# Whole fp32 similarities and projection in a criss-cross attention kernel, row similarities placed between projection units

**Trace summary.** The page is one execution under the profiler, slowest core; times in us unless marked ns, Lnnn a source line. Parts: engine busy times, 40 slices in busy tenths (PEclk is TensorE's granted clock), DMA queues, the critical chain, the costliest instruction groups (busy, mean ns, idle before and its releaser), DMA issues.

```text
span 3102.8 us, 66640 instructions
## 1 busy us (share of the span) xinstructions
PE 2919.2 (94%) x23552; PEld 2550.3 (82%) x23552; DVE 2142.2 (69%) x2585; ACT 1827.3 (59%) x3219; POOL 1201.5 (39%) x839
## 2 busy tenths in 40 slices
PE   6999999999899999989989999999989999999996
PEld 5888888888788888888878888888888888888886
DVE  4767676786667867668666786766867677686765
ACT  4646657465474655746556475564655656566573
POOL 3334434333343333443334333344333443343442
PEclk9999999999999999999999999999999999999998
DMA  5384574936649366493754937549374493845746
GB/s 166 84 284 136 162 261 96 329 93 204 207 98 336 86 218 204 94 346 70 232 180 94 347 74 228 192 105 338 71 250 164 108 336 75 269 154 152 277 92 235
DMA packets 526666, 577.60 MB, mean 186 GB/s; under 512 B 49632, under 2 KB 443360, under 8 KB 526304
## 3 DMA queue, kind: packets, MB, share of 16 engines
q1 hardware_dynamic: 505824, 539.41, 55.1%
q10 hardware_dynamic: 20480, 33.57, 4.1%
HBM read 270.80 MB, written 268.44 MB: 174 GB/s over the span
## 4 chain that ended last, share of the span: by engine, by line
PE 66%; SPq 8%; DVE 6%; issue 6%; DMA 6%; ACT 4%; ACTq 2%; POOL 1%; DVEq 0%; POOLq 0%
PE ps L431 16%; PE ps L432 16%; PE ps L433 15%; DMA v_ring<-v_dram 5%; PE ps L468 4%; PE ps L491 4%; PE ps L492 3%; SPq L369 3%; SPq L353 3%; PE ps L541 3%; PE ps L543 2%; PE ps L542 2%; SPq L393 2%; ACTq L570 2%; DVE q_parts L701 1%
## 5 line engine op out<-in xcount | busy, mean ns | idle before, releaser
L329 POOL TENSOR_TENSOR split_lo<-xs,split_hi 128x1024 fp32r<-128x1024 f32 x304 | 742.4, 2442 | 1293.7 <-ACT split_hi L563 1284.2
L431 PE MATMUL ps<-wv_hi,split_hi 128*128 128x512 f32 x2048 | 817.7, 399 | 3.1 <-DVE v_rows L750 2.4
L432 PE MATMUL ps<-wv_lo,split_hi 128*128 128x512 f32 x2048 | 814.0, 397 | 0.0
L433 PE MATMUL ps<-wv_hi,split_lo 128*128 128x512 f32 x2048 | 806.5, 394 | 0.0
L750 DVE SCALAR_TENSOR_TENSOR v_rows<-ps,v_mul,v_rows 128x512 f16<-128x512 f32 x512 | 368.8, 745 | 471.9 <-ACT v_rows L624 467.9
L624 ACT ACTIVATE v_rows<-ps,v_mul 128x512 f16<-128x512 f32 x512 | 344.2, 682 | 404.0 <-PE ps L433 355.9
L563 ACT ACTIVATE split_hi<-xs 128x1024 fp32r<-128x1024 f32 x304 | 319.8, 1052 | 297.2 <-PE ps L433 200.9
L431 PEld LDWEIGHTS ps<-wv_hi,split_hi 128*128 128x128 f32 x2048 | 386.6, 189 | 98.9 <-DVE v_rows L750 5.7
L433 PEld LDWEIGHTS ps<-wv_hi,split_lo 128*128 128x128 f32 x2048 | 384.0, 187 | 97.7
L432 PEld LDWEIGHTS ps<-wv_lo,split_hi 128*128 128x128 f32 x2048 | 386.3, 189 | 83.7
L883 POOL TENSOR_TENSOR pt<-pt_whole,pt 64x512 f16<-64x512 f32 x192 | 221.9, 1156 | 477.8 <-ACT pt_whole L615 472.2
(11 more groups left out here) (94 smaller groups left out, 5433.5 us busy)
## 6 DMA issues: line engine op xcount, KB each, us to landing
xs<-x_dram SPq DMA_DIRECT2D x256, 512.0 KB, 8.6
v_dram<-v_rows SPq DMA_DIRECT2D x2048, 64.0 KB, 2.1
v_ring<-v_dram SPq DMA_DIRECT2D x256, 512.0 KB, 9.1
out_dram<-xs SPq DMA_DIRECT2D x256, 512.0 KB, 7.4
k_high<-k_high ACTq DMA_DIRECT2D x128, 128.0 KB, 4.8
k_low<-k_low ACTq DMA_DIRECT2D x128, 128.0 KB, 4.7
wv_t_sb<-wv_t_dram SPq DMA_DIRECT2D x1, 1024.0 KB, 6.2
wv_sb<-wv_dram SPq DMA_DIRECT2D x1, 1024.0 KB, 9.9
```

The source lines that it names most:

```text
L329: eng.tensor_tensor(by_row(slot("lo", s)), x_tiles(m, rows_of(s)), by_row(slot("hi", s)).bitcast(F32), ALU.subtract).then_inc(lo_split_poo ...
L431: pe.matmul(dst, lh, rh, start=(c == 0), stop=False)
L432: pe.matmul(dst, lh, rl, start=False, stop=False)
L433: last = pe.matmul(dst, ll, rh, start=False, stop=(c == CH - 1))
```

**Starting point.**

| what | value |
|---|---|
| time, median of 3 runs | 3094.53 us (3093.71 to 3098.98) |
| profiled execution: its time, its span | 3104.73 us, 3102.8 us |
| PE (TensorE) busy | 2919.2 us, 94% |
| PEld (weight loads) busy | 2550.3 us, 82% |
| DVE (VectorE) busy | 2142.2 us, 69% |
| ACT (ScalarE) busy | 1827.3 us, 59% |
| POOL (GpSimd) busy | 1201.5 us, 39% |
| mean granted TensorE clock | 0.99 of full speed |
| POOL split_lo, 128x1024 (L329), mean of one | 2442 ns |
| ACT q_parts, 64x512 (L583), median of one | 683 ns |
| largest parts of the chain that ended last | PE ps L431 16%, L432 16%, L433 15% |

**Computes.**

```python
# x: (16, 512, 64, 64) fp32, Wq, Wk: (64, 512), Wv: (512, 512)
q = jnp.einsum('bchw,oc->bohw', x, Wq) + bq[None, :, None, None]
k = jnp.einsum('bchw,oc->bohw', x, Wk) + bk[None, :, None, None]
v = jnp.einsum('bchw,oc->bohw', x, Wv) + bv[None, :, None, None]
e_h = jnp.einsum('bchw,bcgw->bhwg', q, k)        # along a column
e_h = jnp.where(diag, NEG_INF, e_h)
e_w = jnp.einsum('bchw,bchu->bhwu', q, k)        # along a row
att = jax.nn.softmax(jnp.concatenate([e_h, e_w], axis=3), axis=3)
out = gamma[0] * (out_h + out_w) + x             # v weighted by the two parts of att
```

**Patch.** Similarities become one whole fp32 product over 64 partitions and 128 columns. Queries and keys are kept whole in fp32, so the low parts, the copies and the two more split slots go. Of the 16 projection products only the first is still taken with split operands. The row similarities of unit i - 1 are issued behind the projection of unit i. Similarities use four banks, one a group. All the maxima of x that the scale of v needs are taken within the projection loop, and the order of the output's stores is another.

```diff
@@ constants
-    STORES = [(0, 0), (1, 0), (2, 0), (2, 1), (2, 2), (2, 3), (0, 1), (1, 1), ("x", 7)] + \
-        [(0, 2), (1, 2), (0, 3), (1, 3)] + [(3, q) for q in range(4)]
-    POOL_QK = (0, 4, 8, 12)
+    STORES = [(0, 0), (1, 0), (1, 1), (1, 2), (1, 3), (0, 1), ("x", 7), (0, 2), (0, 3)] + \
+        [(c, q) for c in (2, 3) for q in range(4)]
+    POOL_QK = (0,)
-    EARLY_AMAX = 1
+    EARLY_AMAX = UNITS
@@ column keys of a tile
-            return ap(part[:, 2 * t:2 * t + 1], [(W, H), (1, 4)])
+            return ap(part[:, 2 * t:2 * t + 1], [(W, H), (1, 2)])
@@ which projection products are split
-            return s >= SPLITS or s % 2 == 0
+            return s >= SPLITS or s == 0
@@ TensorE
+                def similarities(n):
+                    if n < GROUPS:
+                        pe.wait_ge(q_made, b * UNITS + n + 1)
+                        pe.wait_ge(k_made, b * UNITS + n + 1)
+                    elif n == GROUPS:
+                        pe.wait_ge(q_turned, b * UNITS + UNITS)
+                    if n >= S_BANKS:
+                        pe.wait_ge(s_out, b * 2 * GROUPS + n - S_BANKS + 1)
+                    for k in range(4):
+                        t = 4 * (n % GROUPS) + k
+                        dst = ps[:, S_BANK + n % S_BANKS, P * k:P * k + P]
+                        if n < GROUPS:
+                            last = pe.matmul(dst, queries[:, P * t:P * t + P], keys[m][:, P * t:P * t + P],
+                                             start=True, stop=True)
+                        else:
+                            last = pe.matmul(dst, q_cols[m][:, t], col_keys(t, keys[m]), start=True, stop=True)
+                    last.then_inc(s_mm, 1)
...
                     if s == 0:
                         v_tiles(b, 0, EARLY)
+                    if s % 2 == 1 and s > 1:
+                        similarities(s // 2 - 1)
+
+                for n in range(GROUPS - 1, 2 * GROUPS):
+                    similarities(n)
-                for n in range(2 * GROUPS):
...
-                        pe.matmul(dst, queries, keys[0], start=True, stop=False)
-                        last = pe.matmul(dst, queries, keys[1], start=False, stop=True)
@@ ScalarE: a unit's queries (the keys' high part and the copies by DMA go)
-                    act.activation(by_parity(q_parts[0:64], i),
-                                   ap(ps[0:64, QK_BANK + i % 2, 0:1], [(W, 2 * ROWS), (1, 2), (2, HALF)]),
-                                   ACT.Identity, bias=bqk_sb[0:64, :])
-                    act.activation(unit_pixels(k_high[m][64:128], i), ps[64:128, QK_BANK + i % 2, :],
-                                   ACT.Identity, bias=bqk_sb[64:128, :]).then_inc(qk_hi, 1)
+                    act.activation(by_parity(queries, i),
+                                   ap(ps[0:CQ, QK_BANK + i % 2, 0:1], [(W, 2 * ROWS), (1, 2), (2, HALF)]),
+                                   ACT.Identity, bias=bqk_sb[0:CQ, :]).then_inc(q_made, 1)
                     if i:
-                        copy_k(i - 1)
+                        similarities_out(i - 1)
@@ VectorE: a unit's keys
-                    dve.wait_ge(qk_hi, b * UNITS + i + 1)
-                    for e in range(2):
-                        dve.scalar_tensor_tensor(
...
-                    last = dve.scalar_tensor_tensor(
...
+                    dve.wait_ge(qk_mm, b * SPLITS + 2 * i + 2)
+                    dve.tensor_scalar(unit_pixels(keys[m], i), ps[CQ:2 * CQ, QK_BANK + i % 2, :], bqk_sb[CQ:2 * CQ, :],
+                                      None, ALU.add).then_inc(k_made, 1)
                     if i < EARLY_AMAX:
                         amax_of_unit(i)
@@ GpSimd: turning a unit's queries, now of 64 partitions
-                    pool.wait_ge(qk_lo, b * UNITS + i + 1)
+                    pool.wait_ge(q_made, b * UNITS + i + 1)
                     if i == 0:
-                        pool.wait_ge(stored[2][0], b * 64 + 16)
+                        pool.wait_ge(stored[1][0], b * 64 + 16)
```

More of the change, by code:

```diff
@@ L62, in criss_cross @@
     ALL_SPLITS = 2 * SPLITS - EARLY // 2
-    QK_SLOTS = 4
     RING = 7
@@ L136, in criss_cross @@
         pt_whole, split_hi = shared(("pt_whole", [P, 2, SET, 64], F32), ("split_hi", [P, 2, 2, CH, P], F32R))
-        pt_first, q_parts, v_ring = shared(("pt_first", [P, 2, SET, 64], F32), ("q_parts", [P, PIX], F32R),
+        pt_first, queries, v_ring = shared(("pt_first", [P, 2, SET, 64], F32), ("queries", [CQ, PIX], F32),
                                            ("v_ring", [P, RING, 2, CH, 2 * P], F16))
-        more_hi, s_row = shared(("more_hi", [P, 2, 2, CH, P], F32R), ("s_row", [P, HALF, 64], F32))
-        more_lo, s_col = shared(("more_lo", [P, 2, 2, CH, P], F32R), ("s_col", [P, HALF, 64], F32))
+        s_row = sb("s_row", [P, HALF, 64], F32)
+        s_col = sb("s_col", [P, HALF, 64], F32)
         with nc.sbuf_tensor("before_weights", [P, CH * PIX - 2 * CH * C], F32), \
@@ L151, in criss_cross @@
             pass
-        xs, v_rows, k_high, k_low, q_cols = [None] * 2, [None] * 2, [None] * 2, [None] * 2, [None] * 2
+        xs, v_rows, keys, q_cols = [None] * 2, [None] * 2, [None] * 2, [None] * 2
         for region in (1, 0):
             m = 1 - region
-            with nc.sbuf_tensor(f"k_high{m}", [P, PIX], F32R) as k_high[m], \
-                    nc.sbuf_tensor(f"k_low{m}", [P, PIX], F32R) as k_low[m], \
-                    nc.sbuf_tensor(f"q_cols{m}", [P, HALF, P], F32R) as q_cols[m]:
+            with nc.sbuf_tensor(f"keys{m}", [CQ, PIX], F32) as keys[m], \
+                    nc.sbuf_tensor(f"q_cols{m}", [CQ, HALF, P], F32) as q_cols[m]:
                 pass
@@ L170, in criss_cross @@
         S_BANK, V_BANK, QK_BANK, PT_BANK = 0, 4, 6, 4
-        V_BANKS = 4
+        V_BANKS, S_BANKS = 4, 4
         OUT_BANKS = (0, 1, 2, 3, 6, 7)
@@ L184, in criss_cross @@
         x_loaded = [sem(f"x_loaded{i}") for i in range(UNITS)]
-        stored = [[sem(f"stored{c}{q}") for q in range(4)] for c in range(2)] + \
-            [[sem(f"stored{c}")] * 4 for c in range(2, CH)]
+        stored = [[sem(f"stored0{q}") for q in range(4)]] + [[sem(f"stored{c}")] * 4 for c in range(1, CH)]
         hi_split = sem("hi_split")
@@ L192, in criss_cross @@
         qk_mm = sem("qk_mm")
-        qk_hi = sem("qk_hi")
-        qk_lo = sem("qk_lo")
-        k_copied = [sem(f"k_copied{i}") for i in range(UNITS)]
+        q_made = sem("q_made")
+        k_made = sem("k_made")
         q_turned = sem("q_turned")
@@ L239, in slot @@
         def slot(part, s):
-            if s < SPLITS and s % QK_SLOTS >= 2:
-                return {"hi": more_hi, "lo": more_lo}[part][:, s % 2]
             return {"hi": split_hi, "lo": split_lo}[part][:, rows_of(s) % 2]
@@ L325, in split_low @@
             wait_hi_split(eng, b, s)
-            if s < SPLITS:
-                eng.wait_ge(x_loaded[s // 2], b * 32 + 32)
+            if s < SPLITS + 2:
+                eng.wait_ge(x_loaded[rows_of(s) // 2], b * 32 + 32)
             slot_free(eng, b, s)
@@ L332, in slot_free @@
         def slot_free(eng, b, s):
-            if s < QK_SLOTS:
+            if s == 0:
                 return
             j = rows_of(s)
-            if s == QK_SLOTS:
+            if j <= 2:
                 eng.wait_ge(v_mm, b * HALF + EARLY)
[L339 to L342, removed]
             else:
@@ L415, in _ @@
             image(B - 1, 1, False)
-            for c, q in [(c, q) for c in range(2) for q in range(4)]:
-                sp.wait_ge(stored[c][q], 16 * B + 16)
-            for c in range(2, CH):
+            for q in range(4):
+                sp.wait_ge(stored[0][q], 16 * B + 16)
+            for c in range(1, CH):
                 sp.wait_ge(stored[c][0], 64 * B + 16)
@@ L448, in v_tiles @@
                     elif t >= V_BANKS - 2:
-                        pe.wait_ge(qk_lo, b * UNITS + UNITS - (V_BANKS - 1 - t))
+                        pe.wait_ge(q_made, b * UNITS + UNITS - (V_BANKS - 1 - t))
+                        pe.wait_ge(k_made, b * UNITS + UNITS - (V_BANKS - 1 - t))
                     last = products(ps[:, V_BANK + t % V_BANKS, :],
@@ L454, in image @@
             def image(b, m):
+                def similarities(n):
[15 more added lines that the diff above has]
+                    last.then_inc(s_mm, 1)
                 for s in range(SPLITS):
                     if s % 2 == 0 and s >= 4:
-                        pe.wait_ge(qk_lo, b * UNITS + s // 2 - 1)
+                        pe.wait_ge(q_made, b * UNITS + s // 2 - 1)
+                        pe.wait_ge(k_made, b * UNITS + s // 2 - 1)
                     dst = ps[:, QK_BANK + s // 2 % 2, 256 * (s % 2):256 * (s % 2) + 256]
@@ L471, in image @@
                         v_tiles(b, 0, EARLY)
-                for n in range(2 * GROUPS):
[L474 to L490, removed]
-                        pe.matmul(dst, queries, keys[0], start=True, stop=False)
```

(60 more changed lines are left out.)

**Outcome.** The kernel now needs 3.3% more time.

The kernel after took 3195.86 us (median; 3189.93 to 3203.97) against 3094.12 us before in the same comparison: a ratio of 1.033, 95% interval 1.0302 to 1.0359. It is slower by 3.3%, where 3080 us were forecast.

The account below looks back on a forecast made before the run. TensorE, busy for 94% of the span at the full clock, was taken to bound the kernel. Terms of -3.0 + 2.4 - 1.3 - 1.5 + 2.5 = -0.9 us an image, -14 us over 16, gave 3080 us, range 3040 to 3122.

Parts of the forecast that it names:

- The new wait: Between row and column similarities: the last turning of the queries on GpSimd delays the columns, +2.5 us an image.
- Row similarities: Row groups of each image: four whole fp32 products take 0.87 us instead of 1.03 us, -1.3 us an image.
- The strided keys: Column similarities: -2.5 us an image if the stride is free, +0.8 us if every pass pays; -1.5 us taken.
- Seven whole projection products in place of split ones: Projections of each image: a whole product takes about 1.74 us, a split one 1.40 us, +2.4 us an image.
- The waits for the low part of the keys: TensorE's waits before split products, 35.7 + 8.0 us for k_low, vanish; with split_hi's 4.5 us, -3.0 us an image.
- The rival named: Column similarities: strided keys pay every pass (+0.8 us), GpSimd's queue delays columns 4 us; 3125 us; slower overall given 0.35.

**Why the prediction was wrong.**

**The main cause.** TensorE loses its full clock (2.4 GHz) in the column similarities, in 15 images of 16, and the sum of the prediction had no term for that: it priced every product at the full clock. The new column products feed 64 of the array's 128 rows, and they begin after a gap of 0.9 us. In the image shown the granted clock falls to 0.50, the 1.2 GHz level, some 2.5 us into that stretch, with TensorE busy throughout. The stretch then takes 11.8 us instead of 7.4, and the first nine products of v run at the low clock too, starting 0.43 instead of 0.23 us apart. In sum the column products kept TensorE busy for 195.9 us, against 118.5 us with the clock kept, and the products of v for 2470.9 us against 2441.0: 107 us more.

Two runs show that in this kernel it takes both conditions. With the queries turned earlier on GpSimd, which removes the gap and leaves the 64 rows, the clock stays at 1.00 in the columns of all images and the kernel takes 3099.12 us (0.9986 of the kernel before). With all 128 rows fed, which leaves two gaps of 0.85 and 0.40 us, it stays at 1.00 too, and the kernel takes 3068.45 us (0.9889). Those two gaps are each shorter than 0.9 us, but the kernel before keeps the clock on 128 rows behind a gap of 1.71 us as well. The strided keys are not the cause: with the keys read without a stride the clock is still lost in 13 of 16 images. The measured ratio of the change is 1.033, so the lost clock with its gap is 1.033 - 0.9986 = 3.4% of the time, about 107 us, the whole of the loss. The profiles agree: TensorE was busy for 3034.8 us after and for 2933.1 us with the gap removed.

A gap is not the only thing that can add to the 64 rows. With nothing changed in the kernel before but that its column products feed 64 rows, it loses the clock in all images without a gap and takes 3180.47 us, against 3104.07 us beside it; with the keys of these products read without a stride as well, it keeps the clock and takes 3098.16 us.

The Trainium skill, in "TensorE: Matmul & The Clock Gate", Part 1, says that the full clock is not the default but is held by activity, and warns of idle gaps between bursts of matmuls. The runs agree as far as the gap goes: with the gap of 0.9 us taken away the clock was kept. But TensorE had no gap above 0.92 us near these falls and was busy while the clock fell in 14 of the 15 images, so being busy, as the profile counts it, was not enough; how many rows the products feed played a part, which the runs on 64 and on 128 rows show.

**The new wait.** The prediction held that the last turning of the queries on GpSimd would come late and delay the columns by 2.5 us an image. The mechanism was right: the turns of the last two units stood behind a split of 2.35 us. The size was 0.9 us, as most of the split and the turns lay beside TensorE's last work: they began at 1263.27 us and took 4.7 us, and TensorE was done with the rows 3.9 us after that start. What failed was to price the wait as idle time alone: in an image that lost the clock it cost 0.9 us of idleness and some 7 us more of busy time (107 us over 15 images).

**Row similarities.** They were forecast at 0.87 us a group, down from 1.03 us, and the sum had no term for the change between products of 128 rows (projection) and of 64 (row group). With 128 rows throughout, a unit of projection and row group takes 4.34 us, of which the group is 0.89 us, near the forecast. On 64 rows a unit takes 4.74 us. Each change between whole fp32 products of 128 and of 64 rows costs 0.2 us: 3.65 instead of 3.45 us from the projection's first product to the group, and 1.09 instead of 0.89 us for the group. That is 0.4 us a unit, so the forecast gain of 1.3 us an image became a loss. It is the likeliest part of the 1% (31 us) between 3099.12 and 3068.45 us; seven units of 16 images make 45 us, of which the gaps of the 128-row kernel, 1.25 us an image, take back 20 us.

**The strided keys.** Their price was left open between nothing and +0.03 us a pass, and the forecast took a value between, -1.5 us an image. It is nothing: 7.41 us for the 64 records of the column products with the stride, 7.40 us without. At the full clock a column group took 0.93 us, down from 1.18 us, so that an image gained 2.0 us.

**The rest.** Seven whole projection products in place of split ones were priced at 1.74 us each; with 128 rows around them two take 3.45 us, near the forecast. The waits for the low part of the keys, 43.7 us in all, went as forecast. Some gain went elsewhere, which was not forecast: with the clock kept and the gap gone TensorE waits 43.7 us for column tiles of v from DRAM instead of 25.9 us, and v's products wait 11.5 us for a split on GpSimd instead of 0.7 us. With the clock kept and the gap gone the change is worth -0.1%, where -0.5% was forecast with a gap of 2.5 us in it.

**The rival named.** The strongest way to the other side was slow strided reads with a longer queue on GpSimd, 3125 us. Its sum is off: with +0.8 us for the reads and 4 us for the queue the terms add up to +2.9 us an image and not +1.9, which is 3141 us; either lies beyond the upper end of the stated range, 3122 us. The time did end on the other side, but by another mechanism and further out.

**What stays open.** Why one of 16 images kept the clock after the same 0.92 us gap isn't settled. Nor is which products count: in one image the clock fell 0.2 us ahead of the first column product, so there only the row groups on 64 rows and the gap lay behind it. Nor does a run tell how much thinning 64-row products bear. What is shown is a bracket. Whole fp32 products that start without a gap keep the clock, and lose it with 0.9 us of idleness ahead. fp32r products of 256 columns lose it when they start every 0.145 us and keep it at 0.12 us.

**What to carry to other kernels.**

Price a product by its rows as well: where a change halves the rows that it feeds, look at the granted clock of that stretch, and leave no gap, even of a microsecond, in front of it or slow reads in it. A wait that a reordering uncovers can cost more than its length when the work behind it is thin; moving the turn of the queries earlier in GpSimd's queue took 3.3% off this kernel (1.033 to 0.9986 of the kernel before). And where whole fp32 products on 64 rows alternate with ones on 128 rows, look for a fixed cost of each change, here 0.2 us.

**What the runs showed of the hardware.**

- The granted clock fell to 0.50 with TensorE busy in the whole of the stretch. With whole fp32 products on 64 rows it fell in 15 of 16 images behind a gap of 0.9 us and in none without; on 128 rows it fell in none, behind two gaps of 0.85 and 0.40 us.
- In the kernel before, restricting the column products to 64 rows lost the clock in all 16 images with strided keys (0.145 us from one product's start to the next) and in none with contiguous ones (0.12 us).
- A change between whole fp32 products on 128 and on 64 rows cost 0.2 us. Between fp32r products of 256 columns it cost little: the first on 64 rows started 0.21 us behind the last on 128 rows (1207.93 to 1208.14 us), where without a change of rows it was 0.18 us (1213.46 to 1213.64 us in the kernel before). The timeline of the whole products shows the weight load of the first 64-row product starting with the product itself, at 1201.81 us, where between 128-row products it starts 0.2 us earlier (1177.78 against 1177.99 us). First the kernel with the turn earlier on GpSimd, then the one with 128 rows:

```profile
1201.81 0.96 PEld L459 LDWEIGHTS ps<-keys,queries 64*128 64x128 f32 x8 [0.33 <-issue]
1201.81 1.16 PE L459 MATMUL ps<-keys,queries 64*128 64x128 f32 x8
```
```profile
1177.78 1.08 PEld L459 LDWEIGHTS ps<-keys,queries 128*128 128x128 f32 x8
1177.99 1.05 PE L459 MATMUL ps<-keys,queries 128*128 128x128 f32 x8
```

- Keys in runs of two fp32 values, 256 bytes apart, cost a whole fp32 product nothing (7.41 against 7.40 us for 64 records), while runs of four values slowed an fp32r product from 0.12 to 0.145 us. The Trainium skill, "SBUF — State Buffer", says in its note on cachelines that two accesses within a 16-byte line are enough for the full bandwidth, so that four fp32 values a line come free. The whole fp32 products agree, with two values a line at no cost; the fp32r products differ, with four values a line at 0.025 us a product, and there the measurement decides.
